# Two tiles of layer 0's output turned by DMA in 16-bit halves, with a new order of work at the seam of the two stages

**Trace summary.** One profiled execution on the slowest core, in us unless ns is written; L12 is line 12 of the kernel. 1 busy time (PEld: TensorE's weight loads), 2 busy tenths in 40 slices (PEclk: granted clock), 3 DMA queues, 4 the chain that ended last, 5 costly groups with the idle time before them and its releaser, 6 DMA issues.

```text
span 849.2 us, 12709 instructions
## 1 busy us (share of the span) xinstructions
PE 829.6 (98%) x4652; PEld 561.8 (66%) x4652; DVE 569.9 (67%) x1307; ACT 403.1 (47%) x535; POOL 448.8 (53%) x285
## 2 busy tenths in 40 slices
PE   9999999999999999898999999999999999999996
PEld 6777475665657484385667577677676775776744
DVE  3567766767667585876766766747657567667587
ACT  4416373645546454733543634444536436354262
POOL 2022403123040405235878789689687886894446
PEclk9999999999999999998999999999999999999999
DMA  9518525161625044887360531433424515311002
GB/s 309 204 46 297 191 101 214 50 223 54 251 64 200 29 186 177 226 314 191 96 170 26 167 107 51 149 99 98 151 75 112 162 37 163 100 50 51 1 26 74
DMA packets 50429, 112.37 MB, mean 132 GB/s; under 512 B 4544, under 2 KB 10944, under 8 KB 50368
## 3 DMA queue, kind: packets, MB, share of 16 engines
q1 hardware_dynamic: 49408, 111.23, 40.3%
q10 hardware_dynamic: 960, 0.34, 0.2%
HBM read 77.47 MB, written 34.08 MB: 131 GB/s over the span
## 4 chain that ended last, share of the span: by engine, by line
PE 68%; POOL 12%; DVE 8%; issue 5%; DMA 3%; ACT 3%; SPq 1%; DVEq 0%; POOLq 0%; ACTq 0%
PE bank L501 15%; PE bank L502 15%; PE bank L503 14%; PE bank L557 7%; PE bank L533 6%; POOL a_raw L1585 4%; POOL a_lo L1590 4%; PE bank L540 3%; POOL a_lo L1596 3%; PE bank L695 3%; DVE scores L1304 2%; DMA r_bc<-r_dram 2%; ACT a_hi L968 1%; DMA wk_sb<-wk 1%; PE bank L667 1%
## 5 line engine op out<-in xcount | busy, mean ns | idle before, releaser
L1548 POOL TENSOR_TENSOR x_lo<-x_raw,x_hi 128x2048 fp32r<-128x2048 f32 (+1 forms) x8 | 35.6, 4448 | 196.3 <-ACT x_hi L873 180.7
L501 PE MATMUL bank<-wo_lo,a_hi 128*128 128x512 f32 x320 | 127.7, 399 | 0.0
L502 PE MATMUL bank<-wo_hi,a_lo 128*128 128x512 f32 x320 | 124.8, 390 | 0.0
L503 PE MATMUL bank<-wo_hi,a_hi 128*128 128x512 f32 x320 | 124.7, 390 | 0.0
L1159 DVE CUSTOM_DVE_ANT_0 scores<-bank,mask_f 128x512 f32<-128x512 f32 x128 | 80.8, 687 | 51.9 <-PE bank L533 51.9
L1590 POOL TENSOR_TENSOR a_lo<-a_raw,a_hi 128x1024 fp32r<-128x1024 f32 x32 | 77.4, 2421 | 50.9 <-ACT a_hi L968 50.9
L501 PE MATMUL bank<-x_lo,wq_hi 128*128 128x512 f32 x256 | 101.1, 395 | 0.5 <-DVE q_lo L1148 0.5
L988 ACT ACTIVATE scores<-scores,sh 128x512 f32<-128x512 f32 x128 | 80.3, 710 | 41.0 <-DVE sh L1329 41.0
L502 PE MATMUL bank<-x_hi,wq_lo 128*128 128x512 f32 x256 | 99.7, 390 | 0.0
L503 PE MATMUL bank<-x_hi,wq_hi 128*128 128x512 f32 x256 | 99.7, 389 | 0.0
L885 ACT ACTIVATE q_hi<-bank,bq_sb 128x512 fp32r<-128x512 f32 x64 | 44.1, 690 | 100.9 <-PE bank L503 97.3
(11 more groups left out here) (179 smaller groups left out, 1668.1 us busy)
## 6 DMA issues: line engine op xcount, KB each, us to landing
u_dram<-u_out SPq DMA_DIRECT2D x8, 2048.0 KB, 7.3
a_raw<-u_dram SPq DMA_DIRECT2D x32, 512.0 KB, 3.7
r_bc<-r_dram SPq DMA_DIRECT2D x56, 256.0 KB, 5.0
x_raw<-x_t SPq DMA_DIRECT2D x8, 1024.0 KB, 5.6
xn<-x_n SPq DMA_DIRECT2D x8, 1024.0 KB, 5.3
xb_dram<-xn SPq DMA_DIRECT2D x8, 1024.0 KB, 5.8
z<-xb_dram SPq DMA_DIRECT2D x32, 256.0 KB, 2.9
out<-z SPq DMA_DIRECT2D x6, 1024.0 KB, 7.3
```

Of the source, the lines that this page charges most:

```text
L501: nc.tensor.matmul(dst, lh, rl, start=first, stop=False)
L502: nc.tensor.matmul(dst, ll, rh, start=False, stop=False)
L503: return nc.tensor.matmul(dst, lh, rh, start=False, stop=last)
```

**Timings so far.**

| What | Value |
|---|---|
| time, median of 3 runs | 851.53 us (850.94 to 853.74) |
| the profiled execution's own time, and its span | 850.99 us, 849.2 us |
| TensorE matmul busy | 829.6 us (98%), 4652 instructions |
| VectorE, ScalarE, GpSimd busy | 569.9 us (67%), 403.1 us (47%), 448.8 us (53%) |
| mean granted clock of TensorE | 0.995 of full speed |
| chain of waits: TensorE, GpSimd, VectorE | 68%, 12%, 8% of the span |
| 128x512 float32 load of `z0` by DMA, 256 KB | 2.9 us from issue to landing (median) |
| DMA queue of the kernel | 111.23 MB, 40.3% of 16 engines' span |

**Reference program.**

```python
# x [2, 2048, 512], ctx [2, 128, 512], mask [2, 2048, 128]
def layer0(q, c, mask):            # 16 heads of 64
    qh, kh, vh = heads(q @ Wq + bq), heads(c @ Wk + bk), heads(c @ Wv + bv)
    a = einsum('bhqd,bhkd->bhqk', qh, kh) * mask
    a = exp(a - max(a)) * mask
    a = a / (sum(a, -1) + 1e-15)
    y = merge(einsum('bhqk,bhkd->bhqd', a, vh)) @ Wo + bo + q
    return (y - mean(y)) / sqrt(var(y) + 1e-5) * gamma + beta
def layer1(q, c):                  # 16 heads of 32
    a = softmax(heads(q @ Wq.T) @ heads(c @ Wk.T).T / sqrt(32))
    y = merge(a @ heads(c @ Wv.T)) @ Wo.T + bo + q
    return (y - mean(y)) / sqrt(var(y) + 1e-5) * gamma + beta
out = layer1(layer0(x, ctx, mask), ctx)
```

**Patch.** Of each block's four tiles, the first two (`TURNED = 2`) are no longer transposed by TensorE. ScalarE splits the normalised float32 tile into its upper and lower 16-bit halves (`split`), one transposing DMA turns them (`turn`), and ScalarE puts the halves together again in SBUF (`join`); GpSimd instead of VectorE then makes the low part of these two tiles. At the seam (block 0) the transposing DMAs are issued ahead of the loads of the next block, the divisors of blocks 6 and 7 are computed before the copy of layer 1's values, ScalarE makes the high parts of layer 1's queries ahead of those of the next block's attention, and the last values of layer 0 are written to four PSUM banks instead of two. In the last block the output product of layer 1 is cut and interleaved with other work. The diff leaves out the declarations.

```diff
...
                lambda k: (put(k, "yt_hi yt_lo", [P, KC, QB], f32r), put(k, "q1_hi q1_lo", [P, C1, QB], f32r)),
+               lambda k: (skip(k, 8), put(k, "yt_raw", [P, KC, QB]), put(k, "halves halves_t", [P, TURNED, 2 * D], u16)),
                lambda k: (skip(k, 16), put(k, "r_first", [P, QT, TW])))
...
         U_BANKS, SUM_BANK = bank[5:7], bank[7]
+        U_END = [*U_BANKS, bank[2], bank[1]]
+        def u_banks(i):
+            return U_BANKS if i < NB - 1 else U_END
+        def u_bank(i, c):
+            return u_banks(i)[c % len(u_banks(i))]
...
                 if i > 0:
-                    sp.wait_ge(yt_psum_ready, QT * (i - 1) + n + 1)
+                    if n < TURNED:
+                        sp.wait_ge(split_ready, TURNED * (i - 1) + n + 1)
+                    else:
+                        sp.wait_ge(yt_psum_ready, (QT - TURNED) * (i - 1) + n - TURNED + 1)
                     sp.wait_ge(rg_ready, 2 * (i - 1) + n // 2 + 1)
                 sp.dma_start(z0[:, n, :], xb_dram[i, n]).then_inc(xb_loaded[n], 16)
+            def turn(i, n):
+                sp.wait_ge(split_ready, TURNED * i + n + 1)
+                sp.dma_start(halves_t[:, n, :].rearrange("p (g q) -> p g q", g=2 * KC), halves[:, n, :],
+                             transpose=True).then_inc(turn_loaded[n], 16)
...
                 more = i + 1 < NB
+                if i == 0:
+                    for n in range(TURNED):
+                        turn(i, n)
                 if more and i != 1:
                     for n in (0, 1):
                         load_u(i + 1, n)
                         load_r(i + 1, n)
+                if i > 0:
+                    for n in range(TURNED):
+                        turn(i, n)
                 if i == 0:
...
                         pe.wait_ge(probs_ready, HG * i + j + 1)
-                    if not (i == 0 and c < 2):
-                        pe.wait_ge(u_saved, (C0 + 1) * i + (c - 1 if c >= 2 else c - 2))
+                    n = len(u_banks(i))
+                    if c >= n:
+                        pe.wait_ge(u_saved, (C0 + 1) * i + c - n + 1)
+                    elif i > 0:
+                        pe.wait_ge(u_saved, (C0 + 1) * i + min(c - 2, 0))
+                    if i == NB - 1 and c == 3:
+                        pe.wait_ge(kv1_done, 1)
                     for part in range(G):
                         h, first = HC0 * c + part // 2, c * P + 32 * part
-                        last = nc.tensor.matmul(U_BANKS[c % 2][32 * part:32 * part + 32, :],
+                        last = nc.tensor.matmul(u_bank(i, c)[32 * part:32 * part + 32, :],
                                                 v0[:, b, first:first + 32], scores[:, h, :],
...
                         pe.wait_ge(z0_ready, QT * i + n - 1)
+                    elif i == 0:
+                        pe.wait_ge(u_saved, (C0 + 1) * NB)
                     elif i == 1:
...
             def queries1(i, c):
-                pe.wait_ge(yt_ready, QT * (i + 1))
+                pe.wait_ge(yt_ready, (QT - TURNED) * (i + 1))
+                pe.wait_ge(turned_low_ready, TURNED * (i + 1))
                 if c >= 2:
...
-            def output1(i, n):
+            def output1(i, n, first=0, last=C1):
                 if i == 0 and n == 0:
...
                         pe.wait_ge(a1_ready, C1 * i + c + 1)
-                        last = nc.tensor.matmul(Z_BANKS[0][:], low[:, c, qcols(0)], wo1_hi[:, c, :],
+                        step = nc.tensor.matmul(Z_BANKS[0][:], low[:, c, qcols(0)], wo1_hi[:, c, :],
                                                 start=False, stop=(c == C1 - 1))
                 else:
-                    for c in range(C1):
-                        last = split_product(Z_BANKS[n % 2][:], (high[:, c, qcols(n)], low[:, c, qcols(n)]),
+                    for c in range(first, last):
+                        step = split_product(Z_BANKS[n % 2][:], (high[:, c, qcols(n)], low[:, c, qcols(n)]),
                                              (wo1_hi[:, c, :], wo1_lo[:, c, :]), c == 0, c == C1 - 1)
-                last.then_inc(o1_ready, 1)
+                if last == C1:
+                    step.then_inc(o1_ready, 1)
...
                 output0(i, 3)
-                transposes(i, 0)
-                transposes(i, 1)
                 if i == 0:
                     pe.wait_ge(u_saved, (C0 + 1) * NB)
                     value_product(L_BANKS[0], wv1_sb, 0, 0).then_inc(kv1_psum_ready, 1)
                 if before:
                     output1(i - 1, 0)
-                if before and i < NB - 1:
-                    output1(i - 1, 1)
+                    output1(i - 1, 1, 0, C1 if i < NB - 1 else C1 // 2)
                 transposes(i, 2)
                 transposes(i, 3)
                 if i == 0:
                     value_product(L_BANKS[1], wv1_sb, 1, 0).then_inc(kv1_psum_ready, 1)
                     pe.wait_ge(wq1_ready, KC)
                 if i == NB - 1:
-                    output1(i - 1, 1)
+                    output1(i - 1, 1, C1 // 2)
+                    output1(i - 1, 2, 0, 2)
                 elif before:
...
                     act.wait_ge(u_psum_ready, C0 * i + c + 1)
-                    nc.scalar.activation(u_out[:, :, c, :], U_BANKS[c % 2][:].rearrange("p (t q) -> p t q", t=QT),
+                    nc.scalar.activation(u_out[:, :, c, :], u_bank(i, c)[:].rearrange("p (t q) -> p t q", t=QT),
                                          ACT.Copy).then_inc(u_saved, 1)
...
+            def split(i, n):
+                act.wait_ge(n0_ready, QT * i + n + 1)
+                if i > 0:
+                    act.wait_ge(logits1_ready, H1 * i)
+                else:
+                    act.wait_ge(attn0_ready, QT)
+                nc.scalar.activation(halves[:, n, :].rearrange("p (h f) -> p h f", h=2),
+                                     z0[:, n, :].bitcast(u16).rearrange("p (f h) -> p h f", h=2),
+                                     ACT.Copy).then_inc(split_ready, 1)
+            def join(i, n):
+                act.wait_ge(turn_loaded[n], 16 * (i + 1))
+                nc.scalar.activation(yt_raw[:, :, qcols(n)].bitcast(u16).rearrange("p c (q h) -> p h c q", h=2),
+                                     halves_t[:, n, :].rearrange("p (h c q) -> p h c q", h=2, c=KC),
+                                     ACT.Copy).then_inc(joined_ready, 1)
             def yt_high(i, n):
-                act.wait_ge(yt_psum_ready, QT * i + n + 1)
-                nc.scalar.activation(yt_hi[:, :, qcols(n)], TQ_BANKS[n % 2][:].rearrange("p (c q) -> p c q", c=KC),
-                                     ACT.Copy).then_inc(yt_hi_ready, 1)
+                if n < TURNED:
+                    act.wait_ge(joined_ready, TURNED * i + n + 1)
+                    turned_rows = yt_raw[:, :, qcols(n)]
+                else:
+                    act.wait_ge(yt_psum_ready, (QT - TURNED) * i + n - TURNED + 1)
+                    turned_rows = TQ_BANKS[n % 2][:].rearrange("p (c q) -> p c q", c=KC)
+                nc.scalar.activation(yt_hi[:, :, qcols(n)], turned_rows, ACT.Copy).then_inc(yt_hi_ready, 1)
             def q1_high(i, c):
                 act.wait_ge(q1_psum_ready, C1 * i + c + 1)
+                if c == 0:
+                    act.wait_ge(joined_ready, TURNED * (i + 1))
                 nc.scalar.activation(q1_hi[:, c, :], TQ_BANKS[c % 2][:], ACT.Identity,
...
                 normal0(i, 0)
+                split(i, 0)
                 normal0(i, 1)
+                split(i, 1)
                 if before:
                     if more:
                         a0_high(i + 1, 0)
+                    for c in range(C1):
+                        a1_high(i - 1, c)
                     if more:
                         a0_high(i + 1, 1)
-                    for c in range(C1):
-                        a1_high(i - 1, c)
-                yt_high(i, 0)
-                yt_high(i, 1)
-                normal0(i, 2)
-                normal0(i, 3)
-                if before and more:
-                    a0_high(i + 1, 2)
+                for n in range(TURNED):
+                    join(i, n)
+                    yt_high(i, n)
+                    if n == (TURNED - 1 if before else 0):
+                        normal0(i, 2)
+                        normal0(i, 3)
                 yt_high(i, 2)
                 yt_high(i, 3)
                 if i == 0:
                     a0_high(1, 0)
                 if before and more:
-                    a0_high(i + 1, 3)
+                    a0_high(i + 1, 2)
                 if i == 0:
                     act.wait_ge(kv1_psum_ready, C1 + B)
                     nc.scalar.activation(wo1_hi[:].rearrange("p c n -> p (c n)"), s_stage[:, 2048:4096],
                                          ACT.Copy).then_inc(w1_hi_ready, 1)
-                    a0_high(1, 1)
                 q1_high(i, 0)
+                if before and more:
+                    a0_high(i + 1, 3)
                 q1_high(i, 1)
```

(65 more changed lines are left out.)

**After the run.** The kernel now needs 1.2% less time.

The changed kernel takes 841.15 us (median of 4 runs, 840.6 to 843.53), the kernel before in the same comparison 851.24 us (850.44 to 853.74): a ratio of 0.9882, 95% interval 0.9853 to 0.9911, so 10 us faster. The profiled execution took 841.66 us, with a span of 839.8 us against 849.2 us.

A forecast was written before the change was run, and what follows sets the result against it. The prediction took TensorE as the bound, busy 829.6 of 849.2 us. Its terms, 6.8 + 4.5 + 1 + 1.5 - 1.8 = 12 us off 851.5 us, gave 839.5 us, range 833 to 850.

The forecast's parts named there:

- The transposes: On TensorE in 8 blocks: eight transposes removed per block give 6.3 us, the switch of shape about 0.5 us more.
- The low part: GpSimd's low part comes too late six times, 2.2 us; moving the second tile's low part behind it returns 1.5 us.
- The seam: Block 0: reordering ScalarE and VectorE removes TensorE's 2.7 us wait and most of the half-clock stretch, 4.5 us.
- the new path: Split, turn and join by DMA stay hidden if the DMA lands within some 10 us; block 0 loses 1 to 2 us.
- The four banks: Waits for bank space, 2.7 us, give only about 1 us, since masking the exponentials paces the same stretch.
- The way to the other side: Transposing DMA over 15 us a tile delays ScalarE, then TensorE, 3 us in each of 8 blocks: 862 us; slower 0.12.

**Why the forecast of 839.5 us held, and where its sum was wrong.**

The main cause of the 10 us: in the second stage, where TensorE is the bound, a block of 512 rows became 1.74 us shorter, in each of blocks 2 to 6 and somewhat less in block 1. 0.91 us of that are the eight transposes that left TensorE (57.11 us a block with all tiles turned by TensorE, 56.20 us with two turned by DMA). Of the other 0.83 us, 0.57 us come from ScalarE and GpSimd serving layer 1's attention ahead of the next block's second tile, so that the low part is there when TensorE asks for it: with that order put back and all tiles on TensorE a block took 57.68 us and the kernel 849.38 us. The rest, some 0.26 us, is read from the traces alone: layer 1's first queries no longer wait, 0.3 us in each of six blocks, for the low part of the transposed tiles, because ScalarE makes their high part before another one of the next block's attention. The turning pays only together with the new order; with the old one the kernel took 864.24 us.

**The transposes, forecast at 6.8 us.** The price was right: 0.91 us a block measured, 0.87 us (0.79 and the switch of shape) forecast. But it was paid in full only in blocks 2 to 6, 4.5 us together. From all tiles on TensorE to two by DMA the kernel went only from 843.08 to 841.15 us, and their intervals overlap. In block 0 the turning lengthened the seam by 2.8 us (54.38 to 57.19 us), block 1, where TensorE waited for the low part again, lost 0.4 us, and block 7 gave 0.25 us. With block 0 left to TensorE and the other seven blocks turned by DMA the kernel took 838.71 us, 4.4 us less than with all tiles on TensorE. Behind the seam these two traces differ by 5.6 us, where the forecast's price gives 6.0 us for seven blocks.

**The low part, forecast at 1.5 us.** The mechanism was right and the size wrong. The forecast took the six waits of the matmul stream, 2.2 us, and expected 1.5 us of them back. In blocks 2 to 6 the time from the product's start to the next product's was 3.39 us before (557.32 to 560.71) and 2.82 us with all tiles on TensorE and the new order (551.48 to 554.30), where the same transposes stand in front: 0.57 us, where the row of waits shows 0.30. In the kernel with two tiles by DMA it is 2.72 us, but 0.10 us of that belong to the transposes that have left. In block 1 the wait stayed, and the product took 0.2 us longer than before (4.03 against 3.86 us), although no transposes stand in front of it. Together some 2.6 us came back. The forecast did not read the weight loads, where the same low part is waited for longer (0.73 us a block); here from the kernel before, then from the changed one:

```profile
PEld bank L764 <- POOL a_lo L1596: 4.9, 7, 1.0
```

```profile
PEld bank L803 <- POOL a_lo L1663: 1.5, 2, 1.0
```

Putting the order back cost more, 6.3 us between the two medians with all tiles on TensorE, or 0.64% by the two ratios, 5.4 us. That is not the price of the old waits: 3.8 us of it fell in block 1, which TensorE reached sooner than in the kernel before. GpSimd began the low part there 1.16 us after TensorE had begun the product (437.89 against 436.73 us), and TensorE waited four times.

**The seam, forecast at 4.5 us less 1.8 us for the new path.** This step failed in both its terms. The old wait of 2.7 us and its slow stretch did go, but a new wait of 3.65 us, of the transposes of tiles 2 and 3 for ScalarE's normalising, came some 11 us earlier, and its own slow stretch with it: the float32 value product behind it took 5.52 us instead of 3.60 us. (How long the slow stretch is differs between executions: with the same seam, and only the last block's order put back, the wait was 4.17 us and that product took 4.17 us.) From the first output product to the last logits of block 0 nothing was gained (57.11 and 57.19 us). ScalarE's order is the reason: split and split (1.06 us each), a wait of 3.12 us for the first transposing DMA, join (1.34 us) and high part stood ahead of the normalising of tiles 2 and 3, which had its factors at 383.4 us and began at 386.2 us. With all tiles on TensorE the stretch took 54.38 us: the reordering gave 2.7 us, not 4.5 (1.2 to 3.6 us in the three kernels that turn block 0 on TensorE). The turning of block 0 then cost 2.8 us even after the 0.9 us of its eight transposes are taken off, so the new path cost some 3.7 us where 1.8 us were allowed. With block 0 alone on TensorE the kernel took 838.71 us.

**The four banks, forecast at 1 us.** Right in size: the first output product starts 1.19 us sooner, and VectorE's masking now ends a wait of 1.1 us there. In the traces of the five other kernels that have the four banks it starts 0.4 to 1.5 us sooner; no run changed the banks alone.

**The last block, not in the sum.** Moving half a product forward left TensorE 1.3 us waiting for VectorE, and the matmuls behind it ran at the half clock. With that order put back the stretch from the third output tile of block 7 to the end took 72.1 instead of 73.4 us, as in the kernel before.

**The way to the other side, 862 us by a slow DMA.** The DMA was never slow: 3.1 us at the median, 7.5 us at most, where some 10 us were allowed. But the danger was real and sat elsewhere. Without the reordering, layer 1's low part was late in blocks 1 to 6 and the kernel took 864.24 us. Before, GpSimd began that low part 2.03 us ahead of TensorE's product. A split on ScalarE took 1.26 us of this lead and the transposes that had left TensorE 0.79 us, so nothing was left. This is read from the times of the instructions; no run moved the splits alone.

So the total held by luck, because two errors met: blocks 1 to 6 gave 9.6 us where 6.7 us were forecast (six times 0.87 us, and 1.5 us), and the seam and the ends together gave nothing (1.19 - 0.08 - 1.29 us) where the sum had the other 5.3 us.

**What to carry to other kernels.**

Work that leaves the bounding engine is worth its start-to-start distance, but the helpers that take it over must be read as a chain: here two splits of 1.06 us on ScalarE, an engine busy for half the time, together with TensorE's coming 0.79 us sooner, turned a gain of 0.9 us a block into a loss of 2.2 us (57.68 to 59.88 us) under the old order. Read the waits of the weight loads too, not only those of the matmuls; here a low part that came late showed 0.73 us there and 0.30 us at the matmul, and cost 0.57 us. And price the same change separately for the first block, where nothing is there to hide behind.

**What the runs showed of the hardware.**

A transposing DMA of 16-bit elements moved a [128 x 1024] tile from SBUF to SBUF in 3.1 us, hardly more than a plain 256 KB load from DRAM (2.9 us). Its issue took 1.24 us of the queue. The kernel's DMA queue had 66,304 packets instead of 49,408, so (66,304 - 49,408) / 16 = 1,056 packets per transpose, of about 250 bytes each. The Trainium skill says on its page "DMA: Bandwidth & Descriptors", section "DMA Transpose (X-bar)", that this path takes 2-byte types (bf16, fp16) only; the detour over halves, 1.06 us to split and 1.37 us to join on ScalarE, fits that, with uint16 as the 2-byte type, and no run here tried a wider one. ScalarE copied 16-bit words taken with a stride of two at the pace of float32: 128x1024 in 1.06 us, as for the attention's high part.

TensorE's clock fell to the 1.2 GHz level behind single waits of 1.3 us (granted 0.73 over 803 to 809 us) and 3.65 us (0.59 over 387 to 394 us), but not behind the wait of 1.58 us ahead of the last block's transposes (1.00 over 782 to 788 us). With the turning kept and the old order put back, the same three waits of 0.4 to 0.74 us were followed by the 1.2 GHz level in blocks 2, 4 and 6 and not in blocks 3 and 5, so these traces do not tell when a wait brings it. Here are the windows of the changed kernel around the 1.3 us wait:

```profile
800.00:803.00 3.00, 1.87 (x14) 1.05 (x6) 2.74 (x12) 2.84 (x6) 1.41 (x1) 1.00 0.00 0
803.00:809.00 6.00, 5.53 (x20) 3.55 (x21) 5.61 (x24) 5.42 (x10) 3.32 (x2) 0.73 0.24 90
809.00:815.00 6.00, 6.00 (x44) 2.13 (x46) 5.44 (x20) 3.38 (x6) 0.87 (x3) 0.99 0.01 1
```

The slow stretch costs as much as the wait: the stretch from those logits to the sums behind them (803.17 to 810.30 us) took 7.13 us, against 5.58 us for the same work in the kernel before (813.84 to 819.42 us) and 5.59 us with the last block's order put back (802.33 to 807.92 us).
